# Attention operands split into high and low fp16: three fp16 products for the descriptors, two for turning V

## The edit

AE (fp32, 4 slots of 384) is replaced by ATH and ATL (fp16, 4 slots of 384 each) in the same space. The exponentials now write back into TB. ScalarE copies B to its fp16 high part and scales A straight into its high part. GpSimd subtracts for the low part of B and scales V into its high part. VectorE multiplies the reciprocals by (1, 1024) in an instruction of its own, waits for the reciprocal ahead of it, and makes the low parts of A and V, two tiles later. `attend` makes 3 fp16 products of 128 columns for the descriptors and 2 with the fp16 identity for V; the eviction of V takes the factor 1024 out. A slot of TB is free for its next tile when the high of A, the low of B and the high of V have been made.

```diff
@@ GpSimd
-            def scaled(i, nt):
-
-                s = nt % NR
...
+            def v_high_b_low(i, nt):
+
+                r, b, c = nt % NR, slice(MID, 2 * MID), slice(2 * MID, 3 * MID)
+                if nt >= NR:
+                    pool.wait_ge(v_done, i * NT + nt - NR + 1)
+                    apart(pool)
+                pool.wait_ge(b_high, i * NT + nt + 1)
+                pool.tensor_tensor(ATL[:, r, b], TB[:, r, b], ATH[:, r, b], ALU.subtract).then_inc(b_low, 1)
                 pool.wait_ge(rr_ready, i * NT + nt + 1)
-                apart(pool)
-                pool.tensor_scalar(AE[:, s, 2 * MID:], AE[:, s, 2 * MID:], RR[:, s, 1:2], None, ALU.mult).then_inc(v_scaled, 1)
+                pool.tensor_scalar(ATH[:, r, c], TB[:, r, c], RR[:, r, 1:2], None, ALU.mult).then_inc(v_high, 1)
@@ ScalarE
-                    act.activation(AE[:, s, 0:MID], TB[:, s, 0:MID], ACT.Copy, scale=RR[:, s, 0:1]).then_inc(a_scaled, 1)
+                    act.activation(ATH[:, s, 0:MID], TB[:, s, 0:MID], ACT.Copy, scale=RR[:, s, 0:1]).then_inc(a_high, 1)
...
+                    for m in range(2):
+                        at = slice((m + 1) * MID, (m + 2) * MID)
+                        act.activation(TB[:, s, at], TB[:, s, at], ACT.Exp, bias=NM[:, s, m:m + 1],
+                                       accum_out=SS[:, s, m:m + 1]).then_inc(exp_done, 1)
                     if nt >= NR:
                         act.wait_ge(v_done, i * NT + nt - NR + 1)
-                    for m in range(2):
-                        at = slice((m + 1) * MID, (m + 2) * MID)
-                        act.activation(AE[:, s, at], TB[:, s, at], ACT.Exp, bias=NM[:, s, m:m + 1],
-                                       accum_out=SS[:, s, m:m + 1]).then_inc(exp_done, 1)
+                        apart(act)
+                    act.wait_ge(exp_done, (i * NT + nt) * 2 + 1)
+                    act.activation(ATH[:, s, MID:2 * MID], TB[:, s, MID:2 * MID], ACT.Copy).then_inc(b_high, 1)
@@ VectorE
-                    v.reciprocal(RR[:, s, :], SS[:, s, :]).then_inc(rr_ready, 1)
+                    ch.after(v.reciprocal(RC[:, s, :], SS[:, s, :]))
+                    v.tensor_tensor(RR[:, s, :], RC[:, s, :], NUM[:, :], ALU.mult).then_inc(rr_ready, 1)
+
+                def a_v_lows(nt):
+
+                    r = nt % NR
+                    v.wait_ge(a_high, i * NT + nt + 1)
+                    v.scalar_tensor_tensor(out=ATL[:, r, 0:MID], in0=TB[:, r, 0:MID], scalar=RR[:, r, 0:1],
+                                           in1=ATH[:, r, 0:MID], op0=ALU.mult, op1=ALU.subtract).then_inc(a_low, 1)
+                    v.wait_ge(v_high, i * NT + nt + 1)
+                    v.scalar_tensor_tensor(out=ATL[:, r, 2 * MID:], in0=TB[:, r, 2 * MID:], scalar=RR[:, r, 1:2],
+                                           in1=ATH[:, r, 2 * MID:], op0=ALU.mult, op1=ALU.subtract).then_inc(v_low, 1)
...
                     if nt >= NR:
-                        v.wait_ge(a_scaled, i * NT + nt - NR + 1)
+                        v.wait_ge(a_high, i * NT + nt - NR + 1)
+                        apart(v)
+                        v.wait_ge(b_low, i * NT + nt - NR + 1)
+                        apart(v)
+                        v.wait_ge(v_high, i * NT + nt - NR + 1)
...
                     if nt >= 1:
                         sums(nt - 1)
+                    if nt >= 2:
+                        a_v_lows(nt - 2)
@@ TensorE, attend
-                    pe.wait_ge(a_scaled, i * NT + nt + 1)
-                    pe.wait_ge(v_scaled, i * NT + nt + 1)
-                    pe.matmul(bank[4][:, 0:MID], AE[:, s, 0:MID], AE[:, s, MID:2 * MID], start=(nt == 0),
-                              stop=(nt == NT - 1)).then_inc(gd_done, 1)
+                    pe.wait_ge(b_low, i * NT + nt + 1)
+                    apart(pe)
+                    pe.wait_ge(a_low, i * NT + nt + 1)
+                    gd = bank[4][:, 0:MID]
+                    pe.matmul(gd, ATH[:, s, 0:MID], ATH[:, s, MID:2 * MID], start=(nt == 0), stop=False)
+                    pe.matmul(gd, ATH[:, s, 0:MID], ATL[:, s, MID:2 * MID], start=False, stop=False)
+                    pe.matmul(gd, ATL[:, s, 0:MID], ATH[:, s, MID:2 * MID], start=False, stop=(nt == NT - 1)
+                              ).then_inc(gd_done, 1)
                     if nt % 4 == 0 and q >= 2:
                         pe.wait_ge(v_read, i * 8 + q - 1)
-                    pe.transpose(bank[5 + q % 2][:, (nt % 4) * P:(nt % 4 + 1) * P], AE[:, s, 2 * MID:],
-                                 ID[:, :]).then_inc(v_done, 1)
+                        apart(pe)
+                    pe.wait_ge(v_low, i * NT + nt + 1)
+                    turned = bank[5 + q % 2][:, (nt % 4) * P:(nt % 4 + 1) * P]
+                    pe.matmul(turned, ATH[:, s, 2 * MID:], IDh[:, :], start=True, stop=False)
+                    pe.matmul(turned, ATL[:, s, 2 * MID:], IDh[:, :], start=False, stop=True).then_inc(v_done, 1)
```

More of the change, by code:

```diff
@@ L74 @@
 W_SCALE = 32.0
+V_SCALE = 1024.0
 F_SCALE = 8.0
@@ L271, in conv_attention_program @@
         TB = arena[:, 0:NR * 2 * QKV].bitcast(F32).rearrange("p (r n) -> p r n", r=NR)
-        AE = arena[:, NR * 2 * QKV:NR * 4 * QKV].bitcast(F32).rearrange("p (r n) -> p r n", r=NR)
+        ATH, ATL = (arena[:, NR * k * QKV:NR * (k + 1) * QKV].rearrange("p (r n) -> p r n", r=NR) for k in (2, 3))
         tail = max(4 * NT * KK, NR * 4 * QKV)
@@ L323, in conv_attention_program @@
         MC4 = RSC[:, :]
+        NUM, RC = sb("NUM", [P, 2], F32), sb("RC", [P, NR, 2], F32)
         NM, SS, RR = (sb(n, [P, NR, 2], F32) for n in ("NM", "SS", "RR"))
@@ L408, in conv_attention_program @@
         ab_done, tb_ready, nm_ready, exp_done = (sem(n) for n in ("ab_done", "tb_ready", "nm_ready", "exp_done"))
-        a_scaled, v_scaled = sem("a_scaled"), sem("v_scaled")
+        a_high, b_high, v_high = sem("a_high"), sem("b_high"), sem("v_high")
+        a_low, b_low, v_low = sem("a_low"), sem("b_low"), sem("v_low")
         b1_split, part_done, part_read = sem("b1_split"), sem("part_done"), sem("part_read")
@@ L810, in _ @@
             put(pool.memset(POWER[:, :], -0.5))
+            put(pool.memset(NUM[:, 0:1], 1.0))
+            put(pool.memset(NUM[:, 1:2], V_SCALE))
             put(pool.memset(B1P[:, :], 0.0))
@@ L943, in image @@
                     if nt >= 1:
-                        scaled(i, nt - 1)
+                        v_high_b_low(i, nt - 1)
                 if more:
                     inverse_root(root_number(i, "next"), CT)
-                scaled(i, NT - 1)
+                v_high_b_low(i, NT - 1)
                 if more:
@@ L1167, in a_scale @@
                     act.wait_ge(rr_ready, i * NT + nt + 1)
-                    act.activation(AE[:, s, 0:MID], TB[:, s, 0:MID], ACT.Copy, scale=RR[:, s, 0:1]).then_inc(a_scaled, 1)
+                    act.activation(ATH[:, s, 0:MID], TB[:, s, 0:MID], ACT.Copy, scale=RR[:, s, 0:1]).then_inc(a_high, 1)
                 def v_out(q):
                     act.wait_ge(v_done, i * NT + 4 * q + 4)
-                    act.activation(V[:, q * CHUNK:(q + 1) * CHUNK], bank[5 + q % 2][:, :], ACT.Copy).then_inc(v_read, 1)
+                    act.activation(V[:, q * CHUNK:(q + 1) * CHUNK], bank[5 + q % 2][:, :], ACT.Copy, scale=1.0 / V_SCALE
+                                   ).then_inc(v_read, 1)
                 for nt in range(NT):
@@ L1687, in image @@
                 sums(NT - 1)
+                a_v_lows(NT - 2)
+                a_v_lows(NT - 1)
                 v.wait_ge(gd_done, i * NT + NT)
@@ L2030, in _ @@
             image(B - 1, False)
-POOL_CONST = 4 + 3 + 2 + 2 + PIECES
+POOL_CONST = 4 + 3 + 2 + 2 + 2 + PIECES
 O_BANK = (2, 3, 5, 6)
```

## The computation

```python
def _L1_conv_ref(x, WA, bA, WB, bB, WV, bV, WR, bR):
    xf = x.reshape(b, c, n)                      # b=16, c=512, n=4096
    A  = einsum('mc,bcn->bmn', WA, xf) + bA      # m = 128
    Bm = softmax(einsum('mc,bcn->bmn', WB, xf) + bB, axis=1)
    Vm = softmax(einsum('mc,bcn->bmn', WV, xf) + bV, axis=1)
    gd = einsum('bmn,bkn->bmk', A, Bm)
    Z  = einsum('bmk,bkn->bmn', gd, Vm)
    out = einsum('cm,bmn->bcn', WR, Z) + bR
...
x = x + _L0_conv_ref(_gn(x), ...)
x = x + _L1_conv_ref(_gn(x), ...)
```

## The kernel as it stood

| what | value |
|---|---|
| median of 3 runs | 737.49 us |
| the profiled execution, its own time | 739.58 us |
| span of its slowest core (core 0), the one shown | 737.7 us |
| spans of the 8 cores | 726.3 to 737.7 us |
| busy share over the span: PE, DVE, ACT, POOL | 81%, 74%, 54%, 33% |
| 295 to 305 us (image 0, tiles of 6 matmuls): PE, DVE, ACT, POOL busy of 10.00 us | 10.00, 9.12, 9.61, 5.26 us |
| 680 to 690 us (image 1, tiles of 12 matmuls): PE, DVE, ACT, POOL busy of 10.00 us | 10.00, 4.20, 6.04, 3.02 us |

### Its profile

The page is one execution under the profiler, slowest core; times in us unless marked ns, Lnnn a source line. Parts: engine busy times, 40 slices in busy tenths (PEclk is TensorE's granted clock), DMA queues, the critical chain, the costliest instruction groups (busy, mean ns, idle before and its releaser), DMA issues.

```text
span 737.7 us, 19393 instructions; the slowest of 8 cores (726.3 to 737.7 us)
## 1 busy us (share of the span) xinstructions
PE 595.7 (81%) x7802; PEld 493.5 (67%) x7802; DVE 548.1 (74%) x1118; ACT 395.6 (54%) x880; POOL 242.3 (33%) x238
## 2 busy tenths in 40 slices
PE   0234771999999997999898684499998998899895
PEld 0234771999999964766443684499988996476542
DVE  5987854788999855997699764377888985574396
ACT  0778680334665657854677464033464666785400
POOL 3886150000343435422698202000033442542200
PEclk9996895999999999889989695599999999999988
DMA  8954998689996830790489999799999773000047
GB/s 255 329 214 193 241 248 221 185 234 244 248 228 154 199 106 0 259 331 26 128 247 299 303 286 247 218 280 255 245 269 232 166 177 103 2 1 1 1 199 257
DMA packets 142505, 144.40 MB, mean 196 GB/s; under 512 B 8656, under 2 KB 127952, under 8 KB 136656
## 3 DMA queue, kind: packets, MB, share of 16 engines
q1 hardware_dynamic: 107984, 126.12, 60.8%
q10 hardware_dynamic: 34432, 17.04, 8.7%
HBM read 82.32 MB, written 60.82 MB: 194 GB/s over the span
## 4 chain that ended last, share of the span: by engine, by line
PE 56%; DVE 23%; ACT 6%; issue 5%; DMA 4%; POOL 3%; SPq 1%; DVEq 0%; ACTq 0%; POOLq 0%
PE bank L1909 29%; PE bank L1929 16%; DVE N L1719 4%; PE bank L1829 3%; DVE N L1339 3%; DVE VB L1584 3%; DVE RAW L1712 3%; PE bank L1849 2%; PE bank L1918 2%; DVE TW L1584 2%; DVE ST L1377 2%; DMA X<-x 1%; DMA filters<-N 1%; ACT YS L978 1%; DMA XS<-convolved 1%
## 5 line engine op out<-in xcount | busy, mean ns | idle before, releaser
L1929 PE MATMUL bank<-N 128*128 128x384 f16 x768 | 143.3, 335 | 0.0
L1909 PE MATMUL bank<-X,TW 128*128 128x120 f16 (+1 forms) x2016 | 122.8, 223 | 23.6 <-DVE TW L1584 19.7
L1909 PEld LDWEIGHTS bank<-X,TW 128*128 128x128 f16 x2016 | 118.6, 100 | 24.7 <-issue 24.7
L1909 PE MATMUL bank<-X,VB 128*128 128x120 f16 (+1 forms) x2016 | 120.1, 220 | 3.4 <-issue 1.6
L1909 PEld LDWEIGHTS bank<-X,VB 128*128 128x128 f16 x2016 | 115.9, 99 | 4.2 <-issue 4.2
L1929 PEld LDWEIGHTS bank<-N 128*128 128x128 f16 x768 | 76.7, 100 | 45.5 <-issue 0.7
L1134 ACT ACTIVATE YS<-bank,VB 128x128 f32<-128x128 f32 x128 | 48.2, 456 | 84.2 <-PE bank L1909 81.7
L836 POOL TENSOR_SCALAR N<-X,NRM 128x512 f32<-128x512 f32 x32 | 31.9, 999 | 178.6 <-DVEq L1333 81.2
L1134 ACT ACTIVATE N<-bank,VB 128x128 f32<-128x128 f32 x128 | 48.2, 457 | 55.6 <-PE bank L1909 55.5
L978 ACT ACTIVATE N<-X,NRM 128x512 f16<-128x512 f32 (+1 forms) x80 | 62.9, 807 | 17.3 <-ACT YS L1134 8.8
L1584 DVE COPY TW<-RAW 32x1536 f16<-32x1536 f16 x88 | 52.4, 595 | 25.8 <-DMA RAW<-filters 18.4
(11 more groups left out here) (198 smaller groups left out, 1103.6 us busy)
## 6 DMA issues: line engine op xcount, KB each, us to landing
X<-x SPq DMA_DIRECT2D x16, 1024.0 KB, 16.4
X<-normalized SPq DMA_DIRECT2D x6, 2016.0 KB, 20.8
RAW<-filters SPq DMA_DIRECT2D x160, 64.0 KB, 4.6
normalized<-N SPq DMA_DIRECT2D x4, 2304.0 KB, 9.5
normalized<-N SPq DMA_DIRECT2D x8, 1152.0 KB, 16.3
convolved<-YS ACTq DMA_DIRECT2D x32, 256.0 KB, 4.9
convolved<-N ACTq DMA_DIRECT2D x32, 256.0 KB, 5.7
out<-RAW SPq DMA_DIRECT2D x16, 512.0 KB, 4.8
```

The lines of the kernel that those rows point to most:

```text
L1909: mm = pe.matmul(o, lhs, rhs, start=(n == 0 and wl == 0 and xl == 0), stop=(n == len(blocks) - 1 and wl == 1))
L1929: mm = pe.matmul(o, pixels(1, t, nt, lo), wt[:, t, :], start=(fresh and t == tiles[0] and lo == 0 and wt is W1h), stop=(last and t == tile ...
```

## Measured

Slower: a run takes 3.8% more time than it did.

The changed kernel takes 765.85 us (median of 4 runs, 764.22 to 767.66) against 738.23 us (734.87 to 739.56) for the kernel before on the same chip: 1.0378 times as long, with a 95% interval of 1.0346 to 1.041. It is slower by 27.6 us, and the time lies above the forecast's range.

What follows compares the result with a forecast made beforehand. TensorE was taken to set the attention loop's pace, with VectorE close behind and overtaking it in many tiles after the change. Terms 7 + 6.5 + 2 - 1.5 - 2 gave 12 us slower: 749 us, range 740 to 760.

Steps and rivals of the forecast that it cites:

- the first tiles and the chain behind the last tile: Start of the attention loop, where VectorE makes image lows, and the work after its last tile: 2 us added.
- VectorE's price a tile: Attention loop: three added VectorE instructions, a 0.2 us multiply and two low parts at 0.23 us each, about 0.65 us.
- The tiles with statistics in image 0: Tiles 12 to 27: VectorE would need 2.9 us against a pace of 2.3 to 2.76; its lag costs about 7 us.
- the slack of the ring of four: Attention loop, tiles 12 to 27 of image 0: buffering over four tiles, subtracted unsized from VectorE's lag, leaving about 7 us.
- idle time that was seen only at a lowered TensorE clock: Tiles 12 to 27 of image 0: VectorE works 2.26 us and idles 0.49 us.
- The tiles of 6 matmuls: Pace 1.31 us; VectorE goes from about 1.0 to 1.65, costing 0.35 us for some 19 tiles: 6.5 us.
- The late tiles of image 1: Last 15 tiles of the second image's attention loop: they return 1.5 us.
- 2 us regained elsewhere: Unspecified place outside the other terms: 2 us may be won back, subtracted from the loss.
- The strongest way to the other side: Attention loop: VectorE's additions all fit its idle time and TensorE's gain is whole, 731 us; faster by over 1%: 0.05.
- TensorE's 6 us: Attention loop: five fp16 products replacing two fp32 ones remove some 0.1 us a tile over 64 tiles, if TensorE stayed the limit.

## Review

### Why the prediction was wrong

The forecast was 749 us, between 740 and 760, slower by over 1% with a chance of 0.80. Measured were 765.85 us. The direction held, and so did the main mechanism, VectorE's added work; the size did not: the kernel got slower by 27.6 us, not by 12. The step that failed most is the 2 us put down, without a row to it, for the first tiles and the chain behind the last tile: they cost about 11 us.

The main cause is VectorE's added work: a multiply behind a wait and two low parts in each of 64 tiles, on an engine that already set the pace of most tiles. These three instructions added to the kernel before, with nothing else changed, made it 1.039 times as long (759.88 us against 731.31), against 1.0378 for the whole change, measured apart from it (765.85 us against 738.23); the changed kernel without them took 1.0095 times the time of before (740.39 us against 733.15).

Point by point, with the terms of the forecast's sum against what the stretches of the two attention loops grew by (from eviction to eviction, on the slowest core of each profile):

- **VectorE's price a tile, forecast 0.65 us.** Right, in part by luck. Where the three instructions meet no other engine they take 0.19 + 0.26 + 0.26 = 0.71 us, and the pace of VectorE went from 1.06 to 1.71 us. The 0.23 us for a low part of 128 columns was said to come from 0.63 us for 512 columns and 0.56 for 384; a line through these two gives 0.42 us for 128.
- **The tiles with statistics in image 0, forecast 2.9 us a tile and 7 us in all.** The pace is 2.90 us. The cost was 8.8 us (37.7 to 46.5 us for tiles 12 to 28). The forecast took off something for the slack of the ring of four, and for idle time that was seen only at a lowered TensorE clock; in a second profile of the kernel before, at full clock, these tiles took 34.7 us, and from the second of them on VectorE never waited more than 0.03 us. Against that profile they cost 11.8 us.
- **The tiles of 6 matmuls, forecast 6.5 us.** Too small: 9.1 us (3.5 in image 0, 5.6 in image 1). The forecast compared VectorE's new time with TensorE's 1.31 us a tile. In image 0 the eviction had in fact gone at 1.17 us a tile on average, with VectorE itself at 1.06 us in most, and the new pace is 1.71 us or, in two of six tiles there and more often in image 1, 1.83 us, where the low part of V lasts 0.46 us beside GpSimd's scaling of V.
- **The first tiles and the longer chain behind the last tile, forecast 2 us. This is the step that failed most.** The first six tiles cost 4.2 and 4.1 us, 8.3 us in all. Before the change VectorE did eviction, maxima, image low and reciprocal there in 1.58 us with no gap, so every added instruction counted in full. GpSimd works almost without a pause in the first of them too, and where it does, the added instructions with two inputs in SBUF wait for it. With the two low parts taken out and only the multiply left, these tiles still took 12.0 us against 9.86 us without it. The chain behind the last tile cost 2.1 us in image 0 and 0.5 in image 1 (6.5 to 8.6 and 5.4 to 5.9 us, medians of the 8 cores). Part of this is TensorE's clock: it waited 2.3 us in all for the last low parts, then had a granted clock of 0.50 (1.2 GHz) for the 3.8 us up to the copy, and its matmul of 512 columns there (two records) lasted 1.91 us. In the second profile of the kernel before the granted clock was 1.00 there and the same matmul lasted 1.02 us. The changed kernel (core 3), then the kernel before (second profile, core 0):

```profile
370.69 1.91 PE L2037 MATMUL bank<-N,TW 128*128 128x512 f32 x2
```

```profile
347.93 1.02 PE L1998 MATMUL bank<-N,TW 128*128 128x512 f32 x2
```

- **Tiles 28 to 31 of image 0, in no term of the forecast.** 0.4 us; against the second profile of the kernel before, where they took 4.96 us, 2.5 us.
- **The late tiles of image 1, forecast a gain of 1.5 us.** 31.93 to 30.34 us, a gain of 1.6 us, but for another reason in the main. TensorE's pace went from 2.28 to 2.23 us a tile and not down by 0.1 us, which is 0.7 us over 14 tiles. The rest is TensorE's lead: it had gone ahead while VectorE was slow in the tiles of 6 matmuls, and the first late tiles still came at VectorE's 1.76 to 1.83 us. With VectorE's three instructions alone added, and TensorE's old products, the same stretch shrank by 2.0 us, to 29.95 us.
- **2 us regained elsewhere.** Not seen. On the slowest cores the loops grew by 25.0 us and the span by 24.8 us; by the medians of the 8 cores the loops grew by 23.9 us and the spans by 28.9, of which 2.5 are the chains behind the last tiles.

With the measured sizes the sum for the loops is 8.8 + 9.1 + 8.3 + 0.4 - 1.6 = 25.0 us. The kernel before had its loops partly at a lowered TensorE clock in this comparison; against its second profile, at full clock, they grew by 28.6 us (medians, 112.11 to 140.75). The strongest way to the other side, that VectorE's work fits into its idle time and TensorE's 6 us are won whole, fell on both halves. VectorE had no such time, and the five fp16 products alone, with nothing added elsewhere, gave 1.001 times the time of before (0.9982 to 1.0037): the 6 us assumed TensorE at its pace in all 64 tiles, and it is so only in the late ones of image 1.

The Trainium skill, "VectorE: DVE Perf Modes", Rules for kernel authors, says of chained VectorE instructions to keep their count low rather than their semaphores. The trace agrees on the count, as each low part of 128 columns cost 0.26 us. It differs on the wait: from the reciprocal to the multiply that waits for it are 0.19 us, and to an instruction that does not wait 0.07 to 0.08 us, so of the multiply's 0.19 us a tile 0.11 are the wait. For instructions this small the measurement decides.

What stays open: without VectorE's additions the kernel is still 7.2 us slower than before. Its loops explain 2.4 us of that (114.49 against 112.11 us) and the chains behind the last tiles 2.6 us (7.1 and 6.9 against 6.0 and 5.4 us). The other 2 us were not placed, nor were the 2.7 us (275.2 to 277.9, medians) by which, with the whole change, the long stretch from that copy to the loop of image 1 grew.

### What to carry to other kernels

Splitting an operand into high and low moves work from TensorE, where it is cheap, to the engines that make the parts, so price the parts on those engines first, for each stage by itself: here TensorE had at best 0.05 us a tile to win and VectorE paid 0.65 us. Read an engine's idle time at the clock that the kernel usually gets; a gap behind TensorE that is seen only where the granted clock is lowered is not slack. The same few instructions cost most in the stage where the engine already runs without a gap, even if that stage is short and looks like a mere start-up.

### What the runs showed of the hardware that was not expected

A VectorE instruction with two inputs in SBUF and GpSimd's instructions wait for each other. The multiply of 2 columns took 0.16 us alone and 0.37 or 0.54 us where GpSimd's normalization of 512 columns was under way, and it ended within 0.01 us of it. It works the other way as well: that normalization takes 0.77 us where it goes first, and took 1.30 us where VectorE's image low of 0.68 us ran inside it. Here the changed kernel, core 3, first tiles of image 0 and then of image 1:

```profile
290.06 1.30 POOL L841 TENSOR_SCALAR TW<-X,NRM 128x512 f32<-128x512 f32 x1
290.20 0.68 DVE L1361 TENSOR_TENSOR N<-YS,N 128x512 f16<-128x512 f32 x1
...
290.99 0.37 DVE L1668 TENSOR_TENSOR RR<-RC,NUM 128x2 f32<-128x2 f32 x1
...
657.76 0.77 POOL L841 TENSOR_SCALAR TW<-X,NRM 128x512 f32<-128x512 f32 x1
657.91 1.16 DVE L1361 TENSOR_TENSOR N<-YS,N 128x512 f16<-128x512 f32 x1
```

The Trainium skill states this in "SBUF — State Buffer", SBUF: two separate sides: VectorE instructions with two SBUF inputs and GpSimd's that read SBUF share a pair of ports under an exclusive lock, held for a whole instruction. The trace agrees for the waiting side. Which side goes first is finer than the records show at a glance: the image low that began 0.14 us into GpSimd's record (290.20) ran at its full speed and GpSimd waited, while the one that began 0.15 us into it (657.91) waited itself, 1.16 us instead of 0.68. Over the eight profiles the image low went first in all 50 cases in which it started 0.09 to 0.14 us into such a record, and waited in all 129 in which it started 0.23 to 0.25 us into it. So the start of a GpSimd record is not the moment at which it takes the ports; here that came about 0.15 us later.

The granted clock was the other surprise. The same kernel, with TensorE busy without a gap, had 0.84 on average between 330 and 340 us in one profile and 1.00 in another, and four of its tiles took 2.76 us each in the one and 2.17 us in the other.
